# Reordering one kernel: attention evacuations, maxima, reciprocals, loads, the output projection and one weight chunk

**Profiler page.** The page is one execution under the profiler, slowest core; times in us unless marked ns, Lnnn a source line. Parts: engine busy times, 40 slices in busy tenths (PEclk is TensorE's granted clock), DMA queues, the critical chain, the costliest instruction groups (busy, mean ns, idle before and its releaser), DMA issues.

```text
span 395.6 us, 5481 instructions
## 1 busy us (share of the span) xinstructions
PE 358.4 (91%) x1982; PEld 268.0 (68%) x1982; DVE 233.3 (59%) x367; ACT 167.5 (42%) x311; POOL 148.5 (38%) x167
## 2 busy tenths in 40 slices
PE   4998958789986999999999987789999999999895
PEld 2998833224874888887789976423278888888684
DVE  0075855657326559999052458476653557999525
ACT  1337345356422257675101335445532326767300
POOL 6035368574920002424105335556566001242400
PEclk8799968999995999999999999699999999999999
DMA  7955133600023634436129242335003043343002
GB/s 228 406 205 167 56 102 109 233 5 0 2 91 109 263 108 125 140 114 214 75 63 330 72 162 76 112 78 209 1 0 108 0 158 109 119 147 107 27 2 106
DMA packets 25324, 46.82 MB, mean 118 GB/s; under 512 B 3026, under 2 KB 16722, under 8 KB 24018
## 3 DMA queue, kind: packets, MB, share of 16 engines
q1 hardware_dynamic: 22706, 45.28, 33.4%
q10 hardware_dynamic: 2592, 1.20, 1.1%
HBM read 36.37 MB, written 2.10 MB: 97 GB/s over the span
## 4 chain that ended last, share of the span: by engine, by line
PE 72%; DVE 10%; issue 6%; ACT 4%; POOL 3%; DMA 3%; SPq 0%; DVEq 0%; ACTq 0%
PE bank L1266 10%; PE bank L1267 10%; PE bank L980 6%; PE bank L981 5%; PE bank L982 5%; PE bank L1002 5%; PE bank L1111 3%; PE bank L1296 3%; PE bank L1122 3%; PE bank L1297 3%; PE bank L1098 3%; PE bank L1271 3%; DVE nrm L797 2%; DMA raw<-in_cond_w_dram 2%; PE bank L987 1%
## 5 line engine op out<-in xcount | busy, mean ns | idle before, releaser
L1266 PE MATMUL bank<-arena,wf 128*128 128x512 f32 x176 | 68.5, 389 | 0.0
L1267 PE MATMUL bank<-arena,wf 128*128 128x512 f32 x176 | 68.5, 389 | 0.0
L682 POOL TENSOR_SCALAR_AFFINE_SELECT ring<-ring 128x512 f32<-128x512 f32 x64 | 40.0, 651 | 26.0 <-ACT ring L544 25.8
L544 ACT ACTIVATE ring<-bank 128x512 f32<-128x512 f32 x64 | 34.8, 604 | 35.5 <-PE bank L1098 35.5
L703 POOL TENSOR_TENSOR xc<-slots,xc 128x512 fp32r<-128x512 f32 x8 | 11.0, 1376 | 86.5 <-ACT xc L589 86.5
L777 DVE TENSOR_REDUCE mx<-bank 128x4 f32<-128x512 f32 (+1 forms) x48 | 30.5, 675 | 17.8 <-PE bank L1061 14.4
L572 ACT ACTIVATE wf<-stage 128x512 fp32r<-128x512 int32 x32 | 19.8, 630 | 47.5 <-PE bank L1271 40.4
L1266 PEld LDWEIGHTS bank<-arena,wf 128*128 128x128 f32 x176 | 33.0, 188 | 6.9
L1267 PEld LDWEIGHTS bank<-arena,wf 128*128 128x128 f32 x176 | 33.0, 188 | 6.9
L937 DVE SCALAR_TENSOR_TENSOR slots<-slots 128x512 f32<-128x512 f32 x22 | 34.6, 1574 | 0.8
L797 DVE RECIPROCAL nrm<-bank 128x128 f32<-128x128 f32 x32 | 28.4, 919 | 10.0 <-PE bank L1122 10.0
(11 more groups left out here) (143 smaller groups left out, 812.5 us busy)
## 6 DMA issues: line engine op xcount, KB each, us to landing
stage<-in_gu_q_dram SPq DMA_DIRECT2D x22, 512.0 KB, 3.5
stage<-in_dn_q_dram SPq DMA_DIRECT2D x10, 512.0 KB, 3.3
stage<-in_cond_w_dram SPq DMA_DIRECT2D x4, 1024.0 KB, 8.7
arena<-arena SPq DMA_DIRECT2D x32, 128.0 KB, 2.1
raw<-in_cond_w_dram SPq DMA_DIRECT2D x3, 1024.0 KB, 7.6
arena<-slots SPq DMA_DIRECT2D x16, 128.0 KB, 2.1
stage<-in_c_w_dram SPq DMA_DIRECT2D x2, 1024.0 KB, 4.9
out_dram<-slots SPq DMA_DIRECT2D x8, 256.0 KB, 5.1
```

The lines of the kernel that those rows point to most:

```text
L544: nc.scalar.activation(exps(i, s), bank[ST_BANK[(8 * b + n) % 3]][:, :], ACT.Exp, scale=QK_SCALE).then_inc(s_exp, 1)
L682: nc.gpsimd.affine_select(out=p, in_=p, compare_op=ALU.is_ge, fill=0.0, base=0, pattern=[[0, GROUPS], [1, S]], channel_multiplier=-1).then ...
L1266: mm(ps[w][:, :], wt[:, w, k, :], xb[:, 0, k, :], start=(k == 0), stop=False)
L1267: mm(ps[w][:, :], wt[:, w, k, :], xb[:, 1, k, :], start=False, stop=(k == KB - 1))
```

**Timings so far.**

| what | value |
|---|---|
| time, median of three runs | 397.14 us (397.09 to 399.73) |
| the profiled execution: its time, its span | 397.66 us, 395.6 us |
| mean granted clock of TensorE, as a share of full speed | 0.957 |
| TensorE (PE) busy | 358.4 us, 91% of the span |
| VectorE (DVE) busy | 233.3 us, 59% |
| ScalarE (ACT) busy | 167.5 us, 42% |
| GpSimd (POOL) busy | 148.5 us, 38% |
| chain that ended last, by engine | PE 72%, DVE 10%, issue 6%, ACT 4%, POOL 3%, DMA 3% |
| a 128x512 matmul of the gate and up stage (L1266), mean | 389 ns |
| a 128x128 reciprocal on VectorE (L797), mean | 919 ns |

**Computes.**

```python
def attn(x, ids):                          # x: (8, 128, 512)
    h = einsum('bsi,boi->bso', x, cond_weight[ids])
    q, k, v = h @ wq.T, h @ wk.T, h @ wv.T          # 32, 8, 8 heads of 16
    q, k = rope(q), rope(k)                          # k, v repeated 4 times
    p = softmax(causal(q @ k.T / 4))
    return (p @ v) @ wo.T

def ffn(x):
    lin = lambda x, q, s, A, B: x @ ((q - 7.5) * s * 0.005).T + 0.02 * (x @ A @ B)
    return lin(silu(lin(x, gate...)) * lin(x, up...), down...)

x = x + attn(x, ids)
c = x @ W.T + b + 2.0 * (x @ lora_A[m]) @ lora_B[m]
return x + ffn(c)
```

**Patch.** Eight places change their order or engine:

- low halves: VectorE splits the first low-rank weights ahead of the residual additions, and writes the low half of the LoRA matrix ahead of the second low-rank split
- V's evacuation by ScalarE moves ahead of the last query tiles of its pair of batches; TensorE waits for it only after the first turned scores
- the scores for the maxima, and the maxima, are issued on another schedule
- the reciprocals stand at other places among the maxima, and `sums` goes ahead of `values`
- the DMAs of the shift and of the LoRA matrices change places
- the first batch is normalised and split on VectorE instead of GpSimd
- `wo` is applied by pairs of batches (256 columns), and the 8 warm matmuls ahead of it go
- ScalarE converts weight chunk 13 ahead of the last hidden tile.

```diff
-LOW = 1 + GROUPS
+LOW = NB - 1
+V_AT = (GROUPS - 1, 1)
-LOW_AT = 6
-WARM = (12, 2, 8)
+WARM = (12, 2)
@@ SyncE
                 pack_q(1, 2)
                 pack_q(1, 3)
-                load_lora()
                 load_shift(2)
                 load_w2()
+                load_lora()
@@ ScalarE, rope_hi(h)
                     for j in range(GROUPS):
                         q_hi(h, j)
                         q_pair(h, j)
-                    act.wait_ge(s_cos, (2 * i + h + 1) * UNITS)
-                    nc.scalar.activation(slots[:, 3, pair_tokens(h)], proj_out(PROJ - 1, h), ACT.Copy).then_inc(s_vT, 1)
+                        if j == V_AT[h]:
+                            act.wait_ge(s_cos, (2 * i + h + 1) * UNITS)
+                            nc.scalar.activation(slots[:, 3, pair_tokens(h)], proj_out(PROJ - 1, h),
+                                                 ACT.Copy).then_inc(s_vT, 1)
@@ ScalarE, exponentials
                         if s >= RING:
-                            act.wait_ge(s_pused, i * 8 + (s - RING) // 4 + 1)
+                            act.wait_ge(s_sums, i * 8 + (s - RING) // 4 + 1)
+                            act.wait_ge(s_vals, i * 8 + (s - RING) // 4 + 1)
@@ ScalarE, after the last gate and up tile
                 tanh(I_TILES - 1)
                 hidden_hi(I_TILES - 2)
+                convert(I_TILES + 2)
                 hidden_hi(I_TILES - 1)
-                for m in range(I_TILES + 2, W_CHUNKS):
+                for m in range(I_TILES + 3, W_CHUNKS):
                     convert(m)
@@ GpSimd, among the masks
-                        if b == 2 and n == 0:
-                            normalise(0)
-                        if b == 2 and n == LOW_AT:
-                            attention_lo(0)
@@ VectorE, attention
                 def reciprocal(b, j):
                     if j == 0:
-                        dve.wait_ge(s_pused, i * 8 + 2 * b + 2)
-                        if b == 2:
-                            dve.wait_ge(s_alo, i * LOW + 1)
-                        if b == 3:
-                            dve.wait_ge(s_alo2, 2 * i + 1)
+                        dve.wait_ge(s_sums, i * 8 + 2 * b + 2)
+                        if b > 1:
+                            dve.wait_ge(s_alo2, i * LOW + b - 1)
...
-                for b in range(NB):
-                    if b == 3:
-                        normalise(1)
-                    read_next(2)
-                    read_next(2 if b == 0 else 1)
-                    for at in (0, 2):
-                        if b == 3 and at == 2:
-                            attention_lo(1)
-                        if b:
-                            reciprocal(b - 1, at)
-                            reciprocal(b - 1, at + 1)
-                        read_next(2)
+                def reciprocals(b, js):
+                    for j in js:
+                        reciprocal(b, j)
+
+                read_next(8)
+                read_next(2)
+                reciprocals(0, (0, 1))
+                read_next(1)
+                reciprocals(0, (2, 3))
+                read_next(2)
+                read_next(2)
+                normalise(0)
+                read_next(2)
+                reciprocals(1, (0, 1))
+                read_next(1)
+                reciprocals(1, (2, 3))
+                attention_lo(0)
+                normalise(1)
+                reciprocals(2, (0, 1, 2, 3))
+                attention_lo(1)
                 normalise(2)
                 attention_lo(2)
@@ VectorE, after attention
+                if i == 0:
+                    resident_lo(1)
                 for k in range(KB):
                     dve.wait_ge(s_wo, i * KB + k + 1)
                     nc.vector.tensor_tensor(xres[:, k, :], bank[4 + k][:, :], xres[:, k, :],
                                             ALU.add).then_inc(s_x1, 1)
-                if i == 0:
-                    resident_lo(1)
-                if i == 0:
-                    resident_lo(2)
                 dve.wait_ge(s_lbhi, i + 1)
                 nc.vector.scalar_tensor_tensor(out=loraBp[:, 1, :], in0=loraB[:, :], scalar=LORA_SCALE,
                                                in1=f(loraBp[:, 0, :]), op0=ALU.mult,
                                                op1=ALU.subtract).then_inc(s_lblo, 1)
                 if i == 0:
+                    resident_lo(2)
                     dve.wait_ge(s_lzero, 1)
@@ TensorE, attention
                 issue(10)
-                pe.wait_ge(s_cos, (2 * i + 2) * UNITS)
-                pe.wait_ge(s_vT, 2 * i + 2)
...
+                def project_out(h, o):
+                    at = pair_tokens(h)
+                    for j in range(GROUPS):
+                        if h:
+                            pe.wait_ge(s_alo, i * GROUPS + j + 1)
+                        last = split3(bank[4 + o][:, at], wow[:, 0, j, P * o:P * o + P], wow[:, 1, j, P * o:P * o + P],
+                                      att[:, 0, j, at], att[:, 1, j, at], j == 0, j == GROUPS - 1)
+                    if h:
+                        last.then_inc(s_wo, 1)
+
                 for b in range(NB):
                     pair(b, 0)
                     issue_next(2)
                     if b:
+                        sums(b - 1, 1)
                         values(b - 1, 1)
-                        sums(b - 1, 1)
-                    issue_next(2 if b == 0 else 1)
+                        issue_next(1)
+                    if b == 0:
+                        pe.wait_ge(s_cos, (2 * i + 2) * UNITS)
+                        pe.wait_ge(s_vT, 2 * i + 2)
                     for p in range(1, 4):
                         pair(b, p)
-                        if b < 2:
-                            issue_next(2 if p < 3 else 0)
-                        else:
+                        if b == 0 or b == 1 and p != 2:
+                            issue_next(2)
+                        elif b > 1:
                             keep_warm(2, S_BANK[0])
                     values(b, 0)
                     sums(b, 0)
                 sums(NB - 1, 1)
                 values(NB - 1, 1)
 
-                keep_warm(WARM[2], 3)
-
                 if i == 0:
                     pe.wait_ge(s_wolo, KB)
-                def project_out(j, o):
-                    return split3(bank[4 + o][:, :], wow[:, 0, j, P * o:P * o + P], wow[:, 1, j, P * o:P * o + P],
-                                  att[:, 0, j, :], att[:, 1, j, :], j == 0, j == GROUPS - 1)
-
-                pe.wait_ge(s_alo2, 2 * i + 2)
-                for j in range(2):
-                    pe.wait_ge(s_alo, i * LOW + 1 + j + 1)
-                    for o in range(KB):
-                        project_out(j, o)
+                pe.wait_ge(s_alo2, i * LOW + 2)
                 for o in range(KB):
-                    for j in range(2, GROUPS):
-                        pe.wait_ge(s_alo, i * LOW + 1 + j + 1)
-                        last = project_out(j, o)
-                    last.then_inc(s_wo, 1)
+                    project_out(0, o)
+                pe.wait_ge(s_alo2, i * LOW + 3)
+                for o in range(KB):
+                    project_out(1, o)
```

More of the change, by code:

```diff
@@ L248, in adaln_attn_ffn @@
         s_ST = sem("s_ST")
-        s_pused = sem("s_pused")
+        s_sums = sem("s_sums")
         s_exp = sem("s_exp")
@@ L658, in wo_lo @@
                                             ALU.subtract).then_inc(s_wolo, 1)
[L660 to L669, removed]
                 for b in range(NB):
@@ L1124, in sums @@
                                   start=(c == 0), stop=(c == 1), tile_position=(0, 32 * m))
-                    last.then_inc(s_pused, 1)
+                    last.then_inc(s_sums, 1)
                 def turn_values(h):
```

**Predicted.** TensorE, busy for 91% of the span, was taken to bound the kernel through its waits and the lower clock after them. Terms 3.2 + 3.9 + 9 + 4 + 4 + 2.5 - 1.5 = 25 us, taken as 23: 374 us, between 368 and 382.

**Effect.** The kernel now needs 5.0% less time.

The changed kernel took 377.33 us (median of 4 runs, 376.07 to 378.89) against 397.12 us before. The ratio is 0.950, with a 95% interval of 0.944 to 0.956. The profiled execution had a span of 375.3 us against 395.6, so 20.3 us less, and a mean granted clock of 0.977 against 0.957.

The account below looks back on a forecast made before the run.

Parts of the forecast that it names:

- the clock gain that the forecast had for attention: Opening of attention: with opening waits shrunk to about 1 us each, the clock should hold, for 2 us in each half.
- 3.9 us of wait: Second linear layer: TensorE's wait for the low half of LoRA should go, 3.9 us.
- 4 us of clock: Behind the LoRA wait: about 20 matmuls at 0.63 us against 0.39 at full clock lose some 4 us.
- 1.5 for a new wait: First half: the low split stands ahead of the residual additions, so TensorE may wait 1.5 us for them.
- The chunk: Feed-forward: the wait for one weight chunk should go in full, as ScalarE has the time for it, 3.2 us.
- Warm matmuls and `wo` by pairs: Output projection: no warm matmuls (1.9 us a half), 256-column matmuls some 0.6 us dearer; 2.5 us gained in all.
- The opposite case that I priced at 22 us: Ahead of `wo`: without warm matmuls TensorE stands, the clock falls for both output projections, 22 us given back, 398 us.
- 9 us of waits: Attention, both halves: of 12.7 us of TensorE's waits, 9 counted as gained.
- The cut of 2 us: Whole kernel: the 25 us sum taken as 23, since waits moved by order tend to come back in part at the next engine.

**Why the prediction was right, and which step was mis-sized.**

The forecast was 374 us (368 to 382), from a sum of 25 us cut to 23; measured were 377.33 us, 19.8 less than before. Direction and mechanism held: TensorE bounds this kernel, and the time gained is idle time of TensorE in front of named matmuls and the lower clock behind one of them. Three pieces make nearly all of it, each measured with one part undone or alone: the opening of attention (about 8 us), the order of the low halves (5.65 us), and one weight chunk (3.7 us). What came back was almost wholly waiting time; most of the clock gain that the forecast had for attention did not come.

- **Opening of attention, about 8 us.** Alone in the kernel before, the earlier evacuation of V, TensorE's later wait for it and the earlier shift DMA took the kernel from 397.7 to 388.7 us (medians); attention was 4.7 and 3.6 us shorter in the two halves. The whole change shortened it by 6.0 and 3.5. TensorE used to stand 2.8 us in each half; it now does its first turned scores and the next scores in that time and stands 0.8 and 1.0 us. Which of the three edits gave how much was not measured.
- **Order of the low halves, 5.65 us.** I forecast 3.9 us of wait and 4 us of clock gained, less 1.5 for a new wait: 6.4. Putting the old order back in the changed kernel made it 382.7 us instead of 377.3. The old wait was 3.94 us plus 0.96 for the LoRA correction, which the sum left out. The clock was worth less than 4 us, which I had priced at about 20 slow matmuls where the trace has 17: with the wait filled by warm matmuls, the kernel before kept full clock there (0.39 us a matmul instead of 0.63). The matmuls behind the wait were 3.5 us faster, and 2.8 us of it reached the next stage, since the LoRA correction came no sooner and its own wait rose to 1.68 us. And the new wait of 1.89 us was near the forecast 1.5, but brought a stretch of lower clock of its own: seven or eight matmuls 0.43 us apart instead of 0.23, some 1.6 us. So errors in both directions partly cancelled in this piece.
- **The chunk, 3.7 us.** Forecast 3.2. Alone it shortened the feed-forward by 1.90 and 1.84 us, with no wait in its place.
- **Warm matmuls and `wo` by pairs, 2.0 us.** Forecast 2.5. This is read from the stages; the part was not run alone. I priced the warm matmuls at 1.90 us, their busy time, which overlaps the first matmul of `wo`; from their start to that of `wo` it was 1.66 us in each half, and `wo` on 256 columns is 0.63 us longer (11.62 against 10.99 us), as forecast. The matmuls of `wo` start 0.12 us apart at 256 columns where they start 0.23 apart at 512. By the Trainium skill, page "TensorE: Matmul & The Clock Gate", Part 1, section "Wait — 56ns, not 53.3ns?", a matmul of N columns at full clock starts N / 2.4 GHz plus about 2.5 ns after the one before it, measured there as 0.216 us for 512 columns; by the same rule 256 columns would take 0.109 us, an estimate. The trace shows both a little longer, 0.227 and 0.12. The opposite case that I priced at 22 us, TensorE standing in front of `wo` with the clock falling for it, did not come: `wo` starts with no idle time.
- **The step that was mis-sized: the clock in attention, 4 us forecast, about 1 measured.** For attention I had 9 us of waits and 2 us of clock in each half, 13 in all; measured were 9.5. The waits were nearly right: TensorE waited 17.1 us in attention before and 8.6 after, 8.5 us less, though less of that than I thought came from the order of maxima, reciprocals, sums and normalisation, which made attention only 1.2 us shorter in both halves together. That leaves about 1 us for the clock and everything else, in one pair of traces; where attention had the same code, its length varied by 0.7 us from trace to trace. I had reckoned that the clock would hold if the opening waits shrank to about 1 us each. They shrank to 0.8 and 1.0 us, and a stretch of about 3 us at the lower clock remained in each half, moved to the first or second batch. The 2.8 us wait was not the whole cause: in the kernel before, the matmuls right behind it were slow in the first half (0.80 us for two scores instead of 0.50) but at full clock in the second, where only those behind the next wait, of 1.44 us, went to the lower clock. With the 2.8 us wait filled by warm matmuls, the first half's clock was full at 53.4 us and still fell behind the 1.44 us wait; in the other half it held through the first batch, that batch was 1.4 us shorter, and TensorE gave it back in front of a shift that SyncE issued behind the LoRA loads. That kernel took 398.8 us against 397.4. What would keep the clock in such a stage of many short waits stays open, as no run here holds it throughout; so does why the mean granted clock of attention rose from 0.89 and 0.92 to 0.96 and brought no more than that 1 us.
- **What holds the second batch of attention now.** With the evacuated values in a buffer of their own, ScalarE no longer waited for the packing DMAs and TensorE's wait for the exponentials fell from 1.23 to 0.48 us, but attention was no shorter (38.95 against 39.03 us): the next matmul waits for maxima that VectorE computes behind four reciprocals. A reciprocal of 128 columns takes 0.92 us there, more than a tensor operation on 512 (0.70 us). This agrees with the Trainium skill, page "VectorE: DVE Perf Modes", section "First, the fixed hardware budget", which has the reciprocal as an iterative divide with a repeat count of 8 on the same pipe of 8 slices of which an addition needs one. Shortening the reciprocals, or moving them further, wasn't tried.

The pieces add up: 8.3 (opening) + 1.2 (rest of attention) + 5.65 + 3.7 + 2.0 = 20.9 us, against 20.3 between the two profiled executions. The low halves count 5.65 us here from another trace; between these two executions they were about 0.4 us less. The cut of 2 us that I took from the sum for waits that come back elsewhere was in the right direction and too small; it came from no row, and without it the forecast, 372 us, would also have had the measured time in its range.

**What to carry to other kernels.**

When one engine carries the chain, sum its waits from the profile, but price each by what stands behind it: a wait whose work can be filled with later work of the same engine pays in full (the chunk and the opening did), while a reordering among engines that all run close to the pace of the stage moves the wait to the next of them. Price a lower clock by the stretch up to the next wait of another origin, not by the number of slow matmuls, since the time saved may only be spent waiting there (behind the LoRA wait 4 us were counted, the matmuls were 3.5 us faster, and 2.8 us reached the next stage; in attention 4 us were counted and about 1 found). And when work is put ahead on a helper engine to spare a late wait, look at what it is now in front of: here the low split spared 4.9 us of waiting and cost 1.9 us one stage earlier, with a lower clock behind it.

**What the runs showed of the hardware that was not expected.**

The granted clock fell to the lower of its two levels (1.2 instead of 2.4 GHz) during or just behind waits of 1.4 and 1.9 us as well as of 3.9 and 4.5 us. A wait of the same length did not always do it: in the second half, behind a wait of 1.12 us in the second batch of attention, eight products with V took 1.06 us in the kernel before and 1.93 us with the opening wait filled. With a 2.8 us wait filled the clock fell all the same, some 3 us later. The stretches at the lower clock were some 3 us long in the changed kernel and 7 to 10 us in the kernel before. The same code of one stage differed from run to run by 1.2 us with this: the second linear layer took 24.31 us in the trace of before, at a mean granted clock of 0.79, and 23.11, 23.16 and 23.18 at 0.85 in three kernels in which it was unchanged.

A low split on VectorE (32x1408) is done twice. In both kernels the second took 1.62 us, while GpSimd did nothing. The first took 2.13 us before, beside GpSimd's low halves of the residual, and 2.71 us in the changed kernel, where it ran beside GpSimd's low halves of the second layer's weights; those took 6.89 us for four, against 5.05 before. With the old order put back into the changed kernel, GpSimd's four took 5.06 us again, and the split, now beside GpSimd's next subtractions, took 2.81 us; these took 6.44 us for four, against 5.47 in the changed kernel, where the split is no longer beside them. So each was slower while the other ran; by which path wasn't tested. An estimate from these rows: with both at their undisturbed times the residual additions would have started 1.1 us sooner (1.62 instead of 2.71 us for the split) and GpSimd would have been free 1.8 us sooner (5.05 instead of 6.89 us), so the new wait of 1.89 us would have been shorter by about 1 us.
